# A graph, attention and mixture-of-experts layer: v's projection taken out of the tile loop, first visits without maxima, the fold inside the stage, and packed edge ranges

## The chip, the cores and the metric

One core of a Trainium2 chip runs the whole layer in one launch. The metric is the device time of an execution in microseconds (us). Three runs of the kernel before took 3229.09, 3232.04 and 3236.78 us; the median is 3232.04 us.

## The reference

```python
xn = layernorm(x)                               # x: 6250 x 512, 100000 edges src -> dst, sorted by dst
# graph attention, with self loops
h = xn @ W.T;  e = leaky(e_src[src] + e_dst[dst], 0.2)
e = exp(e - segment_max(e, dst)[dst]);  alpha = e / segment_sum(e, dst)[dst]
gnn = xn + elu(segment_sum(alpha * h[src], dst) + bias)
# linear attention, 8 heads of 64
q, k, v = relu(xn @ Wq.T), relu(xn @ Wk.T), xn @ Wv.T
attn = (k.T @ v per head) * temperature          # 64 x 64 for each head
mix = (q @ attn / clip(q . ksum, 100)) @ Wproj.T + bproj
x = x + gnn + mix
x = x + experts(layernorm(x))                    # top 2 of 8, 512 -> 256 -> 512, layernorm, gates
```

Since v is linear in xn, k.T @ v is also (k.T @ xn) @ Wv.T.

## The kernel before, in words

Nodes are worked on in 49 tiles of 128 (NT), in fp32. Edges, sorted by target, are in 816 columns of 128 (ET); the edges of a node tile span a range of columns, and a "visit" handles six columns (VT). There are 159 visits for 49 tiles: 19 for the first, two for most of the last twenty. Each engine has its own instruction queue, written out by hand, and semaphores order them; a queue runs in order, so what stands behind a wait waits too. The stages are blocks with a barrier between them.

- Setup (to about 57 us) loads weights and computes for each node tile where its edge range begins and ends (L220 to L330). It writes four words per tile to `ranges`: first column, limit, a shift (from which the visit's number is computed) and a spare.
- Norm stage (L333 to L427, 57 to 175 us): per tile, SP loads x, VectorE computes bn_stats and the normalised rows `xn` (L376) and keeps 1 + rstd and -mean x rstd in `ln_keep` (L378, L379), TensorE turns them, ScalarE copies the turned rows to `hT` and to `qT`. Four buffers each.
- Look-up stage (to 443 us): h = xn @ W.T is written to `h_rows`, and the sources' scores are gathered to edge columns.
- The stage around the change, the "maxima and projections stage" (L619 to L808, 443 to 1103 us). VectorE alone, per tile: it reads ranges for two tiles at once (`load_ranges`, L589, whose bounds are asserted at run time, L593), makes a window of node numbers (L691), and per visit writes six masked 128x128 tiles (L699) and takes two running maxima over three of them each (L704, into `top`, which GpSimd has reset to zero, L676); then it folds `top` (L707 to L711) into `by_node`. TensorE and ScalarE, per tile: k (L778), v (L782), q (L787), each evacuated by ScalarE (L753, L757, L760), then kv += v.T k for pairs of heads and ks += k.T 1 (L794, L795). GpSimd and SP, per tile: x is loaded again to `rest` (half of `fold_w`'s space), scaled by ln_keep (L668, L670), `pbias` is added (L672), and SP stores it to `res_rows` (L651). When all tiles are done, TensorE turns `by_node` (L804), VectorE takes the maxima (L715) and computes p and q of the softmax (L726 to L735), which go to DRAM.
- Fold stage (L811 to L841, 1103 to 1115 us): `wproj` is loaded, kv is scaled and masked to `abT`, and abT @ wproj becomes `fold_w` (L840, L833), `k_head` comes from ks (L830).
- Gathering stage (to 2590 us): GpSimd issues one indirect load of 128 rows of `h_rows` for every edge column (L939), into six buffers; ScalarE copies its indices (L972, once SP has seen the earlier rows land, L921) and computes the exponentials (L977, L978); VectorE makes weight matrices (L1149, L1155, L1162), TensorE multiplies them with the rows (L1052). Every engine loops over `at_tile` from first to limit in steps of six and computes the visit's number by `visit_no`. Per tile come the mix part and the sums, and GpSimd's two 128x1 operations for the next layernorm (L944, L946).
- Routing and experts (to 3230 us), which the diff does not touch.

L172 and L173 are the helper `hold`, which waits and counts up a semaphore of its own.

Of the kernel before, what the change touches and what calls it, by code (L numbers as in the profile page):

```python
# [60 lines left out]
VISIT = 65536 // VT + 1  # L61
# [81 lines left out]
def gps_layer(nc, a, out):  # L143
# [6 lines left out]
    ranges_d = dram("ranges_d", [NT, 4], I32)  # L150
    pq_rows = dram("pq_rows", [2, NP])
    res_rows = dram("res_rows", [NP, D])
    xf_rows = dram("xf_rows", [NP + 2 * P, D + NE])

    with ExitStack() as whole:
# [33 lines left out]
        ranges = sb(graph, "ranges", [1, NT * 4], I32)  # L189
# [3 lines left out]
        with ExitStack() as sc:  # L193
# [5 lines left out]
            ln_keep = sb(sc, "ln_keep", [P, NT, 2])  # L199
# [14 lines left out]
            rout_i = lin_i[0:NT, 0:4]  # L214
# [5 lines left out]
            with ps:  # L220
# [3 lines left out]
                with nc.Block() as block:  # L224
                    @block.sync
                    def _(sp):
# [13 lines left out]
                        sp.wait_ge(ints, 23)  # L240
# [19 lines left out]
                    def _(dve):  # L260
# [51 lines left out]
                        step.done(nc.vector.scalar_tensor_tensor(rout[:, 2:3], off_ps[0:NT, 0:1], float(VT), rout[:, 0:1],  # L312
                                                                 ALU.mult, ALU.subtract))
                        step.done(nc.vector.scalar_tensor_tensor(rout[:, 3:4], rout[:, 1:2], float(VT), rout[:, 0:1],
                                                                 ALU.mult, ALU.add))
                        step.settle()
                        step.done(nc.vector.tensor_scalar(rout[:, 1:2], rout[:, 3:4], float(1 - VT), None, ALU.add))
                        step.settle()
                        step.done(nc.vector.tensor_copy(rout_i, rout[:]))
# [4 lines left out]
            with pj:  # L324
# [9 lines left out]
                with ExitStack() as nm:  # L334
# [4 lines left out]
                    x_in = [sem(f"x_in{s}") for s in range(XR)]  # L339
                    x_free, bn_ready, mv_ready, rstd_ready, xn_ready, T_done, xnT_ready, xnT_kept, e_done, e_kept, ln_kept = (psem("n_" + n) for n in (  # L340
                        "x_free", "bn_ready", "mv_ready", "rstd_ready", "xn_ready", "T_done", "xnT_ready", "xnT_kept", "e_done", "e_kept", "ln_kept"))
                    with nc.Block() as block:
                        @block.sync
                        def _(sp):
                            sp.sem_inc(xn_ready, XR)
                            for t, s, i in tiles(sp, NT, XR):
                                sp.wait_ge(xn_ready, t + 1)
                                sp.dma_start(xb[s][:], a["x"][ds(t * P, P), :]).then_inc(x_in[s], 16)

                        @block.gpsimd  # L350
                        def _(pool):
                            for t, s, i in tiles(pool, NT, XR):
                                pool.wait_ge(mv_ready, t + 1)
                                pool.wait_ge(ln_kept, t + 1)
# [5 lines left out]
                        def _(dve):  # L360
                            dve.sem_inc(ln_kept, XR)
                            dve.sem_inc(T_done, XR)
                            for now, back in lagged(dve, NT, 1, 1, XR):
                                if now:
                                    t, s, i = now
                                    dve.wait_ge(ln_kept, t + 1)
# [4 lines left out]
                                if back:  # L371
# [239 lines left out]
            with ExitStack() as pk:  # L611
# [25 lines left out]
                with nc.Block() as block:  # L637
# [21 lines left out]
                    def _(pool):  # L659
                        nc.gpsimd.memset(zb[:], 0.0).then_inc(zeroed, 1)  # L660
                        for s in (0, 1):
                            nc.gpsimd.memset(top[s][:], 0.0).then_inc(top_clear, 1)
# [1044 lines left out]
```

## Time and profile before

| | before |
|---|---|
| runs, us | 3229.09, 3232.04, 3236.78 |
| profiled execution, us | 3231.72 |
| its span, us | 3229.9 |
| TensorE busy | 2757.8 us (85%) |
| VectorE busy | 2126.7 us (66%) |
| GpSimd busy | 1774.0 us (55%) |
| ScalarE busy | 1474.6 us (46%) |
| mean granted TensorE clock | 0.967 |

The profiled execution lies 0.3 us under the median of the runs. Engines: PE is TensorE's matmul, PEld its weight load, DVE VectorE, ACT ScalarE, POOL GpSimd, SP SyncE; a q behind a name is the engine's sequencer, which waits, branches and computes registers. In a timeline, successive instructions of one line are merged into a row (x6), which begins with the start of the first and the time from there to the end of the last; in brackets stands the idle time before it and what ended it. A matmul in fp32 is two records.

### The profile page before, as it was taken

Reading aid. Unit: us, or ns where it says so; the run is one execution under the profiler, and the core shown is the slowest. Engines: PE = TensorE matmul, PEld = TensorE weight load, DVE = VectorE, ACT = ScalarE, POOL = GpSimd, SP = SyncE. Lnnn points to the kernel's source line nnn. Section 1 sums busy time; section 2 is a strip of 40 time slices with the busy share of each in tenths; the row PEclk is TensorE's granted clock in tenths of the full one; section 3 lists DMA queues with packets and bytes.
Section 4 is the critical chain, followed back from the end, with each engine's and each line's share of the span. In section 5 each row is a group of like instructions: output and inputs, shape, how many; then the busy total and the mean of one; then the engine's idle time right before and its main releaser. Section 6 shows DMA issues by size and latency. Waiting matters only on the chain. (4 is left out here: it accounts for less than half of the span.)

```text
span 3229.9 us, 70400 instructions
## 1 busy us (share of the span) xinstructions
PE 2757.8 (85%) x12906; PEld 1543.7 (48%) x12907; DVE 2126.7 (66%) x5521; ACT 1474.6 (46%) x3850; POOL 1774.0 (55%) x1847
## 2 busy tenths in 40 slices
PE   4979989999999288888888888889999837888885
PEld 4955556666766122223333333334444325666653
DVE  4547788877777545555556665666666665777776
ACT  2545531111111055555556555565565524555553
POOL 1335531122223177777676666666666645777775
PEclk9999999999999699999999999999999957999998
DMA  4335520011111167666677666766776663666665
GB/s 168 99 107 163 162 78 20 32 39 44 47 52 52 40 200 202 202 204 201 210 208 216 210 203 210 220 214 214 215 221 215 207 237 67 109 108 112 109 108 78
DMA packets 203017, 468.47 MB, mean 145 GB/s; under 512 B 43201, under 2 KB 55860, under 8 KB 201687
## 3 DMA queue, kind: packets, MB, share of 16 engines
q0 software_dynamic: 100592, 320.33, 37.1%
q1 hardware_dynamic: 102375, 147.59, 14.3%
q8 instruction: 17, 0.28, 0.0%
q14 instruction: 33, 0.27, 0.0%
HBM read 387.27 MB, written 80.43 MB: 145 GB/s over the span
## 5 line engine op out<-in xcount | busy, mean ns | idle before, releaser
L939 POOL DMA_INDIRECT rows<-h_rows,idx x954 | 945.1, 991 | 485.8 <-issue 252.9
L1052 PE MATMUL acc_ps<-rows,W 128*128 128x512 f32 x1908 | 985.9, 624 | 179.1 <-DMA rows<-h_rows,idx 160.7
L1052 PEld LDWEIGHTS acc_ps<-rows,W 128*128 128x128 f32 x1908 | 304.5, 189 | 800.3 <-issue 533.8
L977 ACT ACTIVATE e_pos<-pqb,es_col 128x128 f32<-128x128 f32 x954 | 372.9, 391 | 155.4 <-issue 89.4
L1155 DVE SCALAR_TENSOR_TENSOR W<-window,dst_col,e_top 128x128 f32<-128x128 f32 x954 | 296.5, 349 | 217.5 <-PE acc_ps L1052 216.0
L978 ACT ACTIVATE e_neg<-pqb,es_col 128x128 f32<-128x128 f32 x954 | 368.0, 386 | 0.0
L699 DVE TENSOR_SCALAR masked<-p_window,dst_col,hi_col 128x128 f32<-128x128 f32 x954 | 281.5, 365 | 43.6 <-DVE p_window L691 41.4
L1149 DVE TENSOR_TENSOR e_top<-e_pos,e_neg 128x384 f32<-128x384 f32 x318 | 172.3, 554 | 191.6 <-ACT e_neg L978 170.6
L972 ACT COPY idx<-src_col 128x2 int32 x477 | 87.5, 188 | 456.1 <-SPq L921 454.1
L676 POOL MEMSET top<- 128x768 f32 x48 | 35.4, 738 | 471.6 <-DVE folded L707 471.6
L1572 PE MATMUL hid_ps<-xsT,w_now 128*128 128x128 f32 x1680 | 215.6, 282 | 67.8 <-issue 60.9
L1572 PEld LDWEIGHTS hid_ps<-xsT,w_now 128*128 128x128 f32 x1680 | 198.3, 194 | 89.7 <-issue 80.7
L1538 POOL DMA_INDIRECT out<-y,idx_add x105 | 196.7, 1873 | 77.9 <-DMA out<-y,idx_add 62.2
L480 POOL TENSOR_SCALAR hot<-lo_row,cst 128x1024 bf16<-128x1024 bf16 x51 | 145.0, 2843 | 107.4 <-PE row_ps L511 99.9
L1582 PE MATMUL o_ps<-w,hidT 128*128 x420 | 199.7, 598 | 0.6 <-ACT hidT L1606 0.6
L787 PEld LDWEIGHTS q_ps<-pxnT,wqkv 128*128 128x128 f32 x1568 | 182.8, 192 | 23.4 <-issue 23.4
L1618 ACT ACTIVATE zn<-z,zrn 128x512 f32<-128x512 f32 x105 | 85.5, 814 | 215.0 <-DVE zrn L1643 215.0
L778 PE MATMUL k_ps<-wqkv,pxnT 128*128 128x512 f32 x392 | 183.1, 610 | 0.0
L787 PE MATMUL q_ps<-pxnT,wqkv 128*128 128x128 f32 x1568 | 183.0, 275 | 0.0
L521 PE MATMUL h_ps<-wg,hxnT 128*128 128x512 f32 x392 | 182.2, 608 | 0.0
L1090 PE MATMUL a_y_ps<-fold_w,qd 128*128 128x512 f32 x392 | 179.9, 602 | 0.0
L782 PE MATMUL v_ps<-wqkv,pxnT 128*128 128x512 f32 x392 | 176.2, 592 | 0.0
(258 smaller groups left out, 4369.8 us busy)
## 6 DMA issues: line engine op xcount, KB each, us to landing
lo_row<-src_lo SPq DMA_DIRECT2D x102, 256.0 KB, 3.3
rows<-h_rows,idx POOLq DMA_INDIRECT x954, 3.8
xb<-in_x SPq DMA_DIRECT2D x49, 256.0 KB, 2.6
h_rows<-hb SPq DMA_DIRECT2D x49, 256.0 KB, 2.1
fold_w<-in_x SPq DMA_DIRECT2D x49, 256.0 KB, 2.6
res_rows<-fold_w SPq DMA_DIRECT2D x49, 256.0 KB, 2.0
a_own<-h_rows SPq DMA_DIRECT2D x49, 256.0 KB, 2.7
a_xr<-res_rows SPq DMA_DIRECT2D x49, 256.0 KB, 3.1
```

What stands on the lines that cost most here:

```text
L521: last = nc.tensor.matmul(h_ps[s][:], hT[s][:, c, :], wg[:, c, :], start=(c == 0), stop=(c == KC - 1))
L699: put = nc.vector.tensor_scalar(masked[:, j, :], window[:], dst_col[:, ds(at_tile + j, 1)], hi_col[:, ds(at_tile + j, 1)], ALU.is_equal, A ...
L778: last = nc.tensor.matmul(k_ps[:], xnT[s][:, c, :], wqkv[:, c, D:2 * D], start=(c == 0), stop=(c == KC - 1))
L787: last = nc.tensor.matmul(q_ps[:, j * P:(j + 1) * P], wqkv[:, c, j * P:(j + 1) * P], xnT[s][:, c, :], start=(c == 0), stop=(c == KC - 1))
L939: nc.gpsimd.indirect_dma_start(G[j][:], None, h_rows, bass.IndirectOffsetOnAxis(ap=idx[:, j:j + 1], axis=0)).then_inc(row_in[j], 16)
L977: nc.scalar.activation(e_pos[:, half, j, :], pqb[s][:, 0, :], ACT.Exp, bias=es_col[:, ds(at_tile + (half * HT + j), 1)])
L978: last = nc.scalar.activation(e_neg[:, half, j, :], pqb[s][:, 1, :], ACT.Exp, bias=es2_col[:, ds(at_tile + (half * HT + j), 1)])
L1052: nc.tensor.matmul(acc_ps[s][:], W[:, j, :], G[j][:], start=(opens and j == 0), stop=(j == VT - 1), skip_group_check=True).then_inc(row_us ...
L1155: nc.vector.scalar_tensor_tensor(W[:, j, :], window[:], dst_col[:, ds(at_tile + j, 1)], e_top[:, half, j % HT, :], ALU.is_equal, ALU.min). ...
L1538: nc.gpsimd.indirect_dma_start(out, bass.IndirectOffsetOnAxis(ap=idx_add[b // IG][:, b % IG:b % IG + 1], axis=0), y[s][:], None, compute_o ...
L1572: last = nc.tensor.matmul(hid_ps[s][:, f * P:(f + 1) * P], w1_now[s][:, c, f * P:(f + 1) * P], rowsT[s][:, c, :], start=(c == 0), stop=(c ...
L1582: last = nc.tensor.matmul(o_ps[s][:], hidT[s][:, f, :], w2[:, ds(e, 1), f, :].rearrange("p o d -> p (o d)"), start=(f == 0), stop=(f == FC ...
```

## The change

Five edits. (1) The norm stage also stores the normalised rows to `xn_rows`, and `ln_keep` goes. (2) In the maxima and projections stage v's projection, its copy and the kv and ks products go; TensorE accumulates instead four 128x512 products of normalised rows (read back to `normed`) with k (`n_ps`), and GpSimd sums k over the tiles (`k_sum`) and forms rest as x + normed + pbias. (3) A tile's first visit writes its masked columns directly to `top`, which is one tile now and no longer reset. (4) The fold runs inside the stage once the tile loop of TensorE has ended; ScalarE and GpSimd do its copies. (5) A tile's range is two words (first column and number of visits in one word, visits before it in another); loops run over visit numbers, and the column is computed from them (`tile_of`, with an assertion), on VectorE and ScalarE alone.

```diff
-VISIT = 65536 // VT + 1
+AT_BITS = 10
@@ norm stage
+                                if back4:
+                                    t, s, i = back4
+                                    sp.wait_ge(xn_ready, t + 1 + XR)
+                                    sp.dma_start(xn_rows[ds(t * P, P), :], xn[s][:]).then_inc(xn_out[s], 16)
...
+                                    dve.wait_ge(xn_out[s], 16 * i + 16)
                                     nc.vector.tensor_scalar(xn[s][:], xb[s][:], mv[s][:, 0:1], sd[s][:, 1:2],
                                                             ALU.subtract, ALU.mult).then_inc(xn_ready, 1)
-                                    nc.vector.tensor_scalar(ln_keep[:, ds(t, 1), 0], sd[s][:, 1:2], 1.0, None, ALU.add)
-                                    nc.vector.scalar_tensor_tensor(ln_keep[:, ds(t, 1), 1], mv[s][:, 0:1], -1.0, sd[s][:, 1:2],
-                                                                   ALU.mult, ALU.mult).then_inc(ln_kept, 1)
@@ ranges
-                _, found = nc.values_load_multi_w_load_instructions(ranges[:, ds(4 * t, 4 * n - 1)], [eng.engine], min_val=-ET, max_val=NT * ET,
-                return [(nc.s_assert_within(found[4 * k], 0, ET - 2 * VT), nc.s_assert_within(found[4 * k + 1], VT + 1, ET - VT + 1),
-                         nc.s_assert_within(found[4 * k + 2], -ET, NT * ET)) for k in range(n)]
+                _, found = nc.values_load_multi_w_load_instructions(ranges[:, ds(2 * t, n + 1)], [eng.engine], min_val=0, max_val=max(ET // VT + 1 << AT_BITS, NT * ET),
+                out, visits_to = [], nc.s_assert_within(eng.snap(found[1] & 0xFFFF), 0, NT * (ET // VT))
+                for k in range(n):
+                    first = nc.s_assert_within(eng.snap(found[2 * k] & ((1 << AT_BITS) - 1)), 0, ET - 2 * VT)
+                    count = nc.s_assert_within(eng.snap(found[2 * k] >> AT_BITS), 2, ET // VT)
+                    out.append((first, visits_to, nc.s_assert_within(eng.snap((visits_to + count) & 0xFFFF), 2, NT * (ET // VT))))
+                    visits_to = out[-1][2]
+            def tile_of(eng, first, start):
+                offset = eng.snap(first - start * VT)
+                return lambda v: nc.s_assert_within(eng.snap(v * VT + offset), 0, ET - VT)
@@ maxima and projections stage, SP
+                                sp.wait_ge(n_done, t + 1)
+                                sp.dma_start(normed[s][:], xn_rows[ds(t * P, P), :]).then_inc(xn_in[s], 16)
...
+                        sp.wait_ge(q_ready, NT + 2)
+                        sp.dma_start(wproj, a["wproj"]).then_inc(wproj_in, 16)
@@ GpSimd
-                            nc.gpsimd.tensor_copy(ln_now[:], ln_keep[:, ds(t, 1), :].rearrange("p o k -> p (o k)")).then_inc(rest_step, 1)
-                            nc.gpsimd.tensor_scalar(rest[s][:], rest[s][:], ln_now[:, 0:1], ln_now[:, 1:2], ALU.mult, ALU.add).then_inc(rest_step, 1)
+                            pool.wait_ge(xn_in[s], 16 * i + 16)
+                            nc.gpsimd.tensor_tensor(rest[s][:], rest[s][:], normed[s][:], ALU.add).then_inc(rest_step, 1)
                             nc.gpsimd.tensor_tensor(rest[s][:], rest[s][:], pbias[:], ALU.add).then_inc(rest_ready, 1)
-                                hold(pool, fold_step, 3 * t + 1)
-                                nc.gpsimd.memset(top[s][:], 0.0).then_inc(top_clear, 1)
+                            pool.wait_ge(kb_ready, t + 3)
+                            pool.wait_ge(ks_added, t + 2)
+                            nc.gpsimd.tensor_tensor(k_sum[:], k_sum[:], kb[s][:], ALU.add).then_inc(ks_added, 1)
@@ VectorE
-                            hold(dve, top_clear, t + 1)
-                            with dve.Fori(first, limit, VT) as at_tile:
-                                v = dve.snap((((at_tile + shift) & 0xFFFF) * VISIT) >> 16)
+                            for h in (0, 1):
+                                for j in range(h * HT, h * HT + HT):
+                                    put = nc.vector.tensor_scalar(top[:, j, :], window[:], dst_col[:, ds(first + j, 1)], hi_col[:, ds(first + j, 1)],
+                                                                   ALU.is_equal, ALU.mult)
+                                put.then_inc(topped, 1)
+                            dve.sem_inc(half_ready, 2)
+                            tile_at = tile_of(dve, first, start)
+                            with dve.Fori(start + 1, stop) as v:
+                                at_tile = tile_at(v)
@@ ScalarE
                             act.wait_ge(k_done, t + 1)
-                            act.wait_ge(kv_done, t + 1)
+                            act.wait_ge(n_done, t + 1)
+                            act.wait_ge(ks_added, t + 1)
                             nc.scalar.activation(kb[s][:], k_ps[:], ACT.Relu).then_inc(kb_ready, 1)
-                            nc.scalar.copy(vb[s][:], v_ps[:]).then_inc(vb_ready, 1)
...
+                            nc.scalar.copy(by_dim[:, c, :], n_ps[c][:]).then_inc(n_copied, 1)
...
+                            nc.scalar.copy(fold_w[:, c, :], n_ps[c][:]).then_inc(folded_in, 1)
@@ TensorE
-                                last = nc.tensor.matmul(v_ps[:], xnT[s][:, c, :], wqkv[:, c, 2 * D:3 * D], start=(c == 0), stop=(c == KC - 1))
+                            pe.wait_ge(xn_in[s], 16 * i + 16)
                             pe.wait_ge(kb_ready, t + 3)
                             for c in range(KC):
-                                nc.tensor.matmul(kv_ps[:, cs], vb[s][:, cs], kb[s][:, cs], start=False, stop=False, skip_group_check=True)
-                                last = nc.tensor.matmul(ks_ps[:, c:c + 1], kb[s][:, cs], C["ones"], start=False, stop=False, skip_group_check=True)
+                                last = nc.tensor.matmul(n_ps[c][:], normed[s][:, c * P:(c + 1) * P], kb[s][:], start=False, stop=False, skip_group_check=True)
+                            last.then_inc(n_done, 1)
...
+                                last = nc.tensor.matmul(k_ps[:, cs], wqkv[:, k, 2 * D + c * P:2 * D + (c + 1) * P], by_dim[:, k, cs],
+                                                        start=(k == 0), stop=(k == KC - 1))
+                            nc.tensor.matmul(n_ps[c][:], abT[:, c, :], wproj[:, c, :], start=True, stop=True).then_inc(fold_done, 1)
@@ the fold stage of its own goes; gathering stage, all engines (GpSimd's shown)
-                            with pool.Fori(first, limit, VT) as at_tile:
-                                v = visit_no(pool, at_tile, shift)
+                            with pool.Fori(start, stop) as v:
```

## Rows read from the trace of the kernel before

**Rows 1.** The page: totals of each engine.

```profile
PE 2757.8 (85%) x12906; PEld 1543.7 (48%) x12907; DVE 2126.7 (66%) x5521; ACT 1474.6 (46%) x3850; POOL 1774.0 (55%) x1847
```

**Rows 2.** Windows: busy of PE, PEld, DVE, ACT, POOL; clock, DMA share, GB/s.

```profile
57.00:175.00 118.00, 117.44 (x574) 117.35 (x574) 66.97 (x228) 68.84 (x193) 35.60 (x90) 1.00 0.32 96
...
443.00:1050.00 607.00, 602.93 (x3140) 413.00 (x3140) 474.83 (x1391) 112.23 (x196) 137.84 (x187) 0.99 0.12 40
1050.00:1087.00 37.00, 0.09 (x1) 0.09 (x2) 27.94 (x79) 0.00 (x0) 9.28 (x13) 0.52 0.12 43
...
1115.00:2590.00 1475.00, 1291.23 (x3570) 513.64 (x3571) 873.83 (x2204) 837.08 (x2709) 1011.47 (x1048) 0.99 0.69 208
```

**Rows 3.** Timeline from the maxima's end through the fold stage.

```profile
1086.91 10.34 PE L804 MATMUL turn_ps<-cst,by_node 128*128 128x128 f32 x49 [39.68 <-DVE by_node L711]
...
1103.20 0.36 SPq L820 DMA_DIRECT2D wproj<-in_wproj  x1
...
1115.14 0.34 SPq L886 DMA_DIRECT2D router<-in_router  x1
```

**Rows 4.** Timeline of TensorE, one tile.

```profile
704.43 3.68 PE L778 MATMUL k_ps<-wqkv,pxnT 128*128 128x512 f32 x8
707.95 3.60 PE L782 MATMUL v_ps<-wqkv,pxnT 128*128 128x512 f32 x8
...
714.95 0.39 PE L794 MATMUL kv_ps<-kb,fold_w 128*128 128x128 f32 x2
...
716.65 0.68 PE L778 MATMUL k_ps<-wqkv,pxnT 128*128 128x512 f32 x1
```

**Rows 5.** Timeline of VectorE, two tiles of two visits.

```profile
840.25 0.29 DVE L691 TENSOR_SCALAR p_window<-cst 128x128 f32<-128x128 f32 x1 [2.79 <-issue]
841.39 1.63 DVE L699 TENSOR_SCALAR masked<-p_window,dst_col,hi_col 128x128 f32<-128x128 f32 x6 [0.85 <-DVE p_window L691]
842.93 1.02 DVE L704 TENSOR_TENSOR top<-top,masked 128x384 f32<-128x384 f32 x2
843.98 1.63 DVE L699 TENSOR_SCALAR masked<-p_window,dst_col,hi_col 128x128 f32<-128x128 f32 x6
...
848.36 0.29 DVE L691 TENSOR_SCALAR p_window<-cst 128x128 f32<-128x128 f32 x1 [0.26 <-DVE by_node L711]
849.49 2.52 DVE L699 TENSOR_SCALAR masked<-p_window,dst_col,hi_col 128x128 f32<-128x128 f32 x6 [0.84 <-DVE p_window L691]
```

**Rows 6.** Register work by line: ns min/median/max; the last is of L699's writes.

```profile
L591 DVEq TENSOR_LOAD <-ranges x53: 743/1032/1306, 444.1 to 2561.7; - x53
...
L593 DVEq FUSED_REGOPS  x196: 183/190/216, 445.4 to 2562.8; - x196
L593 DVEq SEQ_ASSERT  x196: 23/23/41, 445.7 to 2563.0; - x196
...
L172 DVEq FUSED_REGOPS  x427: 51/98/124, 201.6 to 3189.5; - x143
...
L699 DVE TENSOR_SCALAR masked<-p_window,dst_col,hi_col x954: 329/341/1291, 448.0 to 1084.1; 128x128 f32<-128x128 f32 x191
```

**Rows 7.** Timelines of GpSimd in the same stage.

```profile
449.78 1.56 POOL L670 TENSOR_SCALAR fold_w<-fold_w,ln_now 128x512 f32<-128x512 f32 x1 [0.22 <-POOL ln_now L668]
...
849.37 1.27 POOL L672 TENSOR_TENSOR fold_w<-fold_w,pbias 128x512 f32<-128x512 f32 x1
```

**Rows 8.** Groups by line in the stage: busy us, mean ns | idle before.

```profile
L699 DVE TENSOR_SCALAR masked<-p_window,dst_col,hi_col 128x128 f32<-128x128 f32 x954 | 281.5, 365 | 43.6 <-DVE p_window L691 41.4
...
L670 POOL TENSOR_SCALAR fold_w<-fold_w,ln_now 128x512 f32<-128x512 f32 x49 | 39.5, 806 | 10.5 <-POOL ln_now L668 10.5
```

**Rows 9.** DMA issues of the norm stage.

```profile
xb<-in_x SPq DMA_DIRECT2D x42, 256.0 KB, 2.6
```

**Rows 10.** Timeline of GpSimd in the gathering stage.

```profile
1507.48 0.95 POOL L939 DMA_INDIRECT rows<-h_rows,idx  x1 [0.30 <-PE acc_ps L1052]
...
2321.85 1.01 POOL L939 DMA_INDIRECT rows<-h_rows,idx  x1 [2.50 <-PE acc_ps L1052]
```

More of the change, by code:

```diff
@@ L60 @@
 assert LC % 2 == 0 and NT <= LC and LT * NT <= D
[L61 removed]
+AT_BITS = 10
+assert ET <= 1 << AT_BITS and ET // VT << AT_BITS < 1 << 24
 def const_layout():
@@ L622, in gps_layer @@
                 kb = [sb(pk, f"kb{s}", [P, D]) for s in (0, 1)]
-                vb = [fold_w[:, s, :] for s in (0, 1)]
+                normed = [fold_w[:, s, :] for s in (0, 1)]
                 rest = [fold_w[:, 2 + s, :] for s in (0, 1)]
+                k_sum = sb(pk, "k_sum", [P, D])
+                ks_sb = sb(pk, "ks_sb", [P, KC])
+                apart = sb(pk, "apart", [P, KC, P])
+                wproj, by_dim = wqkv[:, :, 0:D], wqkv[:, :, D:2 * D]
+                abT = kb[0][:].rearrange("p (c k) -> p c k", c=KC)
@@ L660, in _ @@
                         nc.gpsimd.memset(zb[:], 0.0).then_inc(zeroed, 1)
-                        for s in (0, 1):
-                            nc.gpsimd.memset(top[s][:], 0.0).then_inc(top_clear, 1)
+                        nc.gpsimd.memset(k_sum[:], 0.0).then_inc(ks_added, 2)
                         pool.wait_ge(pb_in, 16)
@@ L687, in _ @@
                         for t, s, i in tiles(dve):
-                            first, limit, shift = range_of(t)
+                            first, start, stop = range_of(t)
                             if not isinstance(t, int) or t > 0:
@@ new lines, in _ @@
+                            last.then_inc(n_done, 1)
+                        for c in range(KC):
+                            nc.tensor.matmul(n_ps[c][:], zb[:, 0:P], zb[:], start=False, stop=True, skip_group_check=True).then_inc(n_closed, 1)
+                        pe.wait_ge(ks_added, NT + 2)
+                        pe.wait_ge(q_ready, NT + 2)
+                        for c in range(KC):
+                            last = nc.tensor.matmul(q_ps[:, c:c + 1], k_sum[:, c * P:(c + 1) * P], C["ones"], start=True, stop=True)
@@ L964, in _ @@
                             hold(act, pq_in[s], 32 * i + 32)
-                            first, limit, shift = range_of(t)
-                            with act.Fori(first, limit, VT) as at_tile:
-                                v = visit_no(act, at_tile, shift)
+                            first, start, stop = range_of(t)
+                            tile_at = tile_of(act, first, start)
+                            with act.Fori(start, stop) as v:
+                                at_tile = tile_at(v)
                                 def indices(p):
@@ L1062, in _ @@
                             t, s, i = now
-                            first, limit, shift = range_of(t)
+                            first, start, stop = range_of(t)
                             pe.wait_ge(mixed_ready, t + 1)
-                            visit(visit_no(pe, first, shift), s, True)
+                            visit(start, s, True)
                         if back:
@@ L1075, in _ @@
                                 denominators(t + 4)
-                            with pe.Fori(first + VT, limit, VT) as at_tile:
-                                visit(visit_no(pe, at_tile, shift), s, False)
+                            with pe.Fori(start + 1, stop) as v:
+                                visit(v, s, False)
                         if back5:
@@ L1188, in _ @@
                             t, s, i = now
-                            with dve.Fori(first + VT, limit, VT) as at_tile:
-                                visit(visit_no(dve, at_tile, shift), at_tile, False)
-                            last = visit_no(dve, limit - 1, shift)
-                            hold(dve, summed, last + 2)
+                            tile_at = tile_of(dve, first, start)
+                            with dve.Fori(start + 1, stop) as v:
+                                visit(v, tile_at(v), False)
+                            hold(dve, summed, stop + 1)
                             nc.vector.tensor_tensor(w_sum[:, 0:HT, :], w_sum[:, 0:HT, :], w_sum[:, HT:VT, :], ALU.add).then_inc(half_summed, 1)
```

171 lines of the change are left out of this document (78 added, 93 removed).

## The prediction, written before the change was run

> **What bounds the kernel now.** I read the page's totals first [rows 1]: no engine is busy all through, so I cut the span into stages [rows 2]. The stage that the diff rewrites runs from 443 us to 1103 us. Up to 1050 us TensorE is busy 603 of 607 us, and one would take it for the bound. But from 1050 to 1087 us TensorE does nothing (0.09 us) while VectorE still works, and TensorE's first transpose waits 39.68 us for `by_node` [rows 3]. So two independent chains run side by side, TensorE with ScalarE (projections) and VectorE alone (edge maxima), and VectorE's is the longer by 40 us. TensorE's tile takes 12.22 us (704.43 to 716.65) [rows 4]; VectorE's takes 8.11 us for two visits (840.25 to 848.36), and where a pair's ranges are read ahead of the window VectorE idles 2.79 us instead of 0.26, so a read costs 2.5 us [rows 5]. A visit is 2.59 us (841.39 to 843.98). There are 159 visits (L699's 954 instructions by six), 49 tiles, 24 such reads inside the loop. Then come 16 us of transposes and small steps and 12 us of a fold stage of its own, which begins with the load of `wproj` [rows 3]. The gathering stage takes 1475 us [rows 2]; in its full tiles GpSimd issues a gather every 1.25 us (0.95 and a gap of 0.30) [rows 10].
>
> **v's projection.** TensorE loses v and kv with ks (714.95 to 716.65, 1.70 us). v is four products of 128x512, eight records like k's, which take 3.52 us (704.43 to 707.95); the four new products have that shape too, 3.5 us [rows 4]. So they cancel, and 12.22 - 1.70 = 10.5 us are left, 83 us less over 49 tiles. All of it is hidden: TensorE already ends 40 us before VectorE. It now ends near 447 + 49 x 10.5 = 962 us, the folding (16 small products, four copies, `wproj`) near 990 us; the cover is VectorE's loop, and without it the folding would cost some 20 us. ScalarE has 112 us of work in 607 [rows 2]; the four activations of v go, the fold's copies come, nobody waits.
>
> **The fold stage** goes: 1103.20 to 1115.14 us [rows 3], **-12.0**.
>
> **First visits without maxima (VectorE).** Before, from the window's start to the second visit are 840.25 to 843.98, 3.73 us [rows 5]. After: the window, then the queue no longer passes the wait for cleared tiles, the loop's MOVE, its variable, the visit number (a FUSED_REGOPS of 98 ns [rows 6]); I take 0.59 of the 1.14 us off, so 0.55; six writes of 0.257 us (a sixth of 842.93 less 841.39) 1.54; then the loop's entry with its own register work, of which I let 0.31 us show. 2.40 us, so 1.33 less per tile, **-65** (bounds -50 and -80).
>
> **Loop visits.** The visit number goes, and `tile_of` comes with an assertion: FUSED_REGOPS 190 and SEQ_ASSERT 23 ns on VectorE [rows 6]. A visit's first write already follows the last maximum without slack (843.98 against 843.95 [rows 5]), so it shows: I take +0.26 us in 61 visits (159 less two per tile), **+16** (0 to 25).
>
> **Packed ranges.** TENSOR_LOAD takes 1032 ns for seven words and 743 for three (the last tile's, the shortest) [rows 6]: -0.29. But four assertions per pair become seven, 0.27 us each with their spacing: +0.81, and seven mask, shift and add steps of 0.03 to 0.1 us come: +0.5. +1.0 per pair, 24 pairs, **+24** (0 to +35) on VectorE.
>
> **What GpSimd does beside it.** This is the term that decides. GpSimd's `pbias` add, 128x512 with two inputs in SBUF, takes 1.27 us. At 848.36's tile it starts at 849.37, and VectorE's six masks take 2.52 us instead of 1.63 [rows 5, 7]. Where it falls in VectorE's wait for ranges nothing is lost: L699's mean is 365 ns [rows 8] against a median of 341 ns [rows 6], 24 ns x 954 = 22.9 us, some 25 hits of 0.90 us: today a reset of `top` ties GpSimd to VectorE's tile, and its one add per tile falls half of the time on the ranges. After, the resets and ln_now's copy and the tensor_scalar L670 go, and per tile come three such adds: rest+normed, +pbias, k_sum+kb, tied to TensorE's tile. VectorE's other streams, `top` and `folded`, have two SBUF inputs too: at 449.78 L670 takes 1.56 us instead of its mean of 0.81 while maxima run [rows 7, 8], so these two kinds do exclude each other as well. Only the reads of ranges can swallow an add whole: 2.8 + 1.0 = 3.8 us x 24 = 91 of about 600 us; the other waits of a tile are 0.25 us, shorter than an add. I take that 8 in 10 of 147 adds hit, a little under the 85% that this leaves: 147 x 0.8 x 0.90 = **+106**, less the **-22.9** of today. Bounds: only masks are held, 954 x 0.257 = 245 of 600 us, 0.41 x 147 x 0.90 = 54; every add hits, 132.
>
> The Trainium skill (SBUF — State Buffer, Who interferes with whom) says that a VectorE instruction in a two-port mode and a GpSimd instruction exclude each other for the whole instruction, and that VectorE instructions with two SBUF inputs contend with GpSimd instructions that read SBUF. The masks in the trace agree (0.90 us lost of 1.27); that a maximum of VectorE waits for an add of GpSimd no row shows. By the rule the sum keeps its 106, without its second half it has 54.
>
> Waits added: GpSimd waits for kb before k_sum, and behind that stand the next tile's rest and SP's store to `res_rows`; TensorE waits for `normed`, SP for n_done, ScalarE for ks_added. GpSimd needs 3 x 1.27 us of 10.5, a load lands in 2.6 us [rows 9] and is issued two tiles ahead: covered, 0. SP issues two loads and a store per tile: DMA share 0.12 in this stage [rows 2].
>
> **Norm stage.** SP stores every tile of normalised rows: 49 more issues, and the share of 0.32 [rows 2] doubles. TensorE is busy 117.4 of 118 us, loads run four tiles (8 us) ahead of a 2.6 us landing [rows 9]; VectorE loses two operations of 0.15 us that bind nothing. The last store lands about when ScalarE ends: **+1** (0 to +6). The setup's ranges save one step: 0.
>
> **Gathering stage.** In full tiles GpSimd's gaps are 0.30 us with or without register work [rows 10], so a shorter visit number brings nothing. Where ranges are read it waits 2.50 us [rows 10], and ScalarE, which gives it its indices, reads them too. I let these reads grow by 0.8 us, a little less than VectorE's [rows 6]: 24 x 0.8 = 19, less 4 for visit numbers: **+15** (-10 to +35).
>
> **Sum.** -12 - 65 + 16 + 24 + 106 - 22.9 + 1 + 15 = +62. The profiled execution took 3231.7 us (span 3229.9), 0.3 us under the median of the runs, so 3294 us.
>
> **Rivals.** (a) The adds collide little: the loads' rhythm puts them into VectorE's idle time, or only a third hit. The price falls by the row to today's 23, and the rest counts: 3294 - 83 = 3211 us, faster. The point from which it decides is 49 hits of 147, where the other terms' -44 are used up. For it: half of today's adds cost nothing. Against: those sit in the ranges by a tie that goes. Chance 0.20. (b) Every add hits and the ranges' reads cost their upper bounds: +26 +11 +20, 3351; with masks alone held it is 3242, still slower. Chances 0.15 and 0.20. (c) The change does what it says and TensorE was the bound: 83 + 12 us less, 3137 us. TensorE's 40 us wait speaks against it; 0.02. My forecast's own case has 0.43.
>
> A measurement of this kernel can tell 0.2% (6.5 us) from no change. Slower comes from the forecast, (b) and the masks-only case, 0.78, less what their lower ends lose to no change; faster from (a) and (c), 0.20, most of it kept: faster 0.20, same 0.05, slower 0.75. The range leaves out (c), the end of (a) and (b)'s upper end: 3210 to 3335.
>
> **What would show it.** Right: TensorE's tile near 10.5 us, its loop ending near 962 us and a wait for `by_node` of over 100 us; masks and maxima with records of 1.2 us, up to a hundred; first transpose near 1130 to 1145 us; a `p_window` wait of about 3.8 us at pairs; no stage between the small steps and the gathers. Wrong: the mean of the write into `top` and `masked` near 0.34 us, the first transpose before 1060 us, or a gathering stage more than 35 us off 1475.

## The result, and the profile of the changed kernel

The changed kernel takes 3299.14 us (median of 8 runs, 3296.90 to 3302.83); the kernel before, run beside it on the same chip, takes 3234.28 us (8 runs, 3229.09 to 3242.69). The ratio is **1.020**, with a 95% interval of 1.0189 to 1.0212: slower, by 65 us. The profiled execution took 3298.95 us with a span of 3297.2 us; 3294 had been forecast. Beside the experiments the kernel before took 3227 to 3228 us, so their times are compared through the ratio to it, and traces stage by stage.

First the windows of the changed kernel (columns as in [rows 2]), cut where its stages change:

```profile
57.00:175.00 118.00, 118.00 (x579) 118.00 (x578) 63.06 (x139) 70.09 (x193) 35.90 (x92) 1.00 0.66 208
...
444.00:960.00 516.00, 515.47 (x2357) 325.33 (x2358) 423.58 (x949) 83.43 (x147) 200.52 (x150) 0.99 0.25 76
960.00:1153.00 193.00, 10.83 (x52) 7.65 (x52) 131.77 (x421) 6.35 (x17) 1.70 (x4) 0.53 0.01 5
```

TensorE is busy up to 960 us, does 11 us of work in the next 193 and waits. GpSimd works 200 us in the first of the two windows; before, it had 138 up to 1050 us [rows 2]. The timeline of TensorE at the loop's end:

```profile
959.92 1.03 PE L837 MATMUL n_ps<-zb 1*128 1x512 bf16 x4
960.88 1.05 PE L841 MATMUL q_ps<-cst,k_sum 128*128 128x1 f32 x8
962.50 5.23 PE L847 MATMUL k_ps<-wqkv 128*128 128x128 f32 x32 [0.57 <-ACT wqkv L792]
968.82 3.67 PE L853 MATMUL n_ps<-wqkv,kb 128*128 128x512 f32 x8 [1.09 <-POOL kb L701]
1153.67 3.47 PE L859 MATMUL turn_ps<-cst,by_node 128*128 128x128 f32 x16 [181.18 <-DVE by_node L741]
```

The folding is done by 972.5 us, and the first transpose waits 181 us for VectorE's `by_node`, where it waited 40 [rows 3]. It starts at 1153.67 instead of 1086.91: 66.8 us later, as much as the whole loss; what follows nearly cancels. Behind it, transposes and small steps up to the gathering stage's first load take 15.7 instead of 28.2 us (no fold stage, -12.6); from there to the first gather it is 15.1 instead of 12.4 (+2.7); first to last gather 1463.9 instead of 1451.9 (+12.0); the rest is 1.6 shorter. Together +67.3, the difference of the spans.

So VectorE's loop has to be read. Its groups and GpSimd's in the changed kernel, from 444 to 1153 us (columns as in [rows 8]):

```profile
L730 DVE TENSOR_SCALAR masked<-p_window,dst_col,hi_col 128x128 f32<-128x128 f32 x660 | 245.5, 441 | 30.1 <-DVE top L735 22.6 <-DVE top L720 7.5
L735 DVE TENSOR_TENSOR top<-top,masked 128x384 f32<-128x384 f32 x220 | 117.2, 572 | 0.0
L720 DVE TENSOR_SCALAR top<-p_window,dst_col,hi_col 128x128 f32<-128x128 f32 x294 | 104.4, 426 | 12.4 <-DVE p_window L716 12.4
L698 POOL TENSOR_TENSOR k_sum<-k_sum,kb 128x512 f32<-128x512 f32 x49 | 70.3, 1434 | 304.2 <-ACT kb L783 304.2
L693 POOL TENSOR_TENSOR fold_w<-fold_w 128x512 f32<-128x512 f32 x49 | 66.1, 1348 | 0.0
L695 POOL TENSOR_TENSOR fold_w<-fold_w,pbias 128x512 f32<-128x512 f32 x49 | 63.6, 1299 | 3.8
...
L737 DVE TENSOR_TENSOR folded<-top 128x384 f32<-128x384 f32 x49 | 32.6, 666 | 7.2
L739 DVE TENSOR_TENSOR folded<-folded 128x128 f32<-128x128 f32 x49 | 22.9, 468 | 1.7
L741 DVE TENSOR_TENSOR by_node<-folded 128x128 f32 x48 | 22.9, 478 | 11.8 <-DVE folded L739 11.8
L716 DVE TENSOR_SCALAR p_window<-cst 128x128 f32<-128x128 f32 x49 | 19.0, 388 | 90.4 <-issue 84.3 <-DVE by_node L741 6.1
```

The same writes that took 365 ns on average [rows 8] take 441 and 426, with a median of 341 ns still, which is what an undisturbed one takes. Summed over all instructions of the loop, what exceeds each line's median is 124.7 us; it was 23 before. I call this the **held time**. One tile shows how it arises, VectorE's timeline first, then GpSimd's of the same stretch:

```profile
849.10 0.29 DVE L716 TENSOR_SCALAR p_window<-cst 128x128 f32<-128x128 f32 x1 [3.57 <-issue]
849.64 4.33 DVE L720 TENSOR_SCALAR top<-p_window,dst_col,hi_col 128x128 f32<-128x128 f32 x6 [0.26 <-DVE p_window L716]
853.90 1.62 DVE L730 TENSOR_SCALAR masked<-p_window,dst_col,hi_col 128x128 f32<-128x128 f32 x6
```

```profile
849.29 1.27 POOL L698 TENSOR_TENSOR k_sum<-k_sum,kb 128x512 f32<-128x512 f32 x1 [6.60 <-ACT kb L783]
850.51 1.27 POOL L693 TENSOR_TENSOR fold_w<-fold_w 128x512 f32<-128x512 f32 x1
851.86 1.27 POOL L695 TENSOR_TENSOR fold_w<-fold_w,pbias 128x512 f32<-128x512 f32 x1
```

Six writes take 4.33 instead of 1.63 us, 2.70 more, under three adds that follow one another. When TensorE's loop is over, there are no adds, and VectorE's tiles are undisturbed; the tile from the window at 1064.82 to the next one is the model for what is left of the other terms:

```profile
1064.82 0.29 DVE L716 TENSOR_SCALAR p_window<-cst 128x128 f32<-128x128 f32 x1 [3.57 <-issue]
1065.36 1.63 DVE L720 TENSOR_SCALAR top<-p_window,dst_col,hi_col 128x128 f32<-128x128 f32 x6 [0.26 <-DVE p_window L716]
1067.19 1.62 DVE L730 TENSOR_SCALAR masked<-p_window,dst_col,hi_col 128x128 f32<-128x128 f32 x6 [0.21 <-DVE top L720]
...
1071.58 0.29 DVE L716 TENSOR_SCALAR p_window<-cst 128x128 f32<-128x128 f32 x1 [0.26 <-DVE by_node L741]
```

From window to window 6.76 us where it was 8.11 [rows 5]; a read of ranges makes the window wait 3.57 us instead of 2.79 [rows 5].

### The profile page after: what moved, and what is told of

Read it like the earlier page. It is cut to its first block and busy times, and to the rows that moved or that the text cites. A ratio compares the mean times of both kernels' runs of the same rounds, so it can differ in the third digit from the quotient of the medians.

```text
span 3297.2 us, 68921 instructions
## 1 busy us (share of the span) xinstructions
PE 2679.0 (81%) x12166; PEld 1462.2 (44%) x12167; DVE 2169.5 (66%) x5312; ACT 1448.1 (44%) x3818; POOL 1829.6 (55%) x1802
## 5 line engine op out<-in xcount | busy, mean ns | idle before, releaser
L730 DVE TENSOR_SCALAR masked<-p_window,dst_col,hi_col 128x128 f32<-128x128 f32 x660 | 245.5, 441 | 30.1 <-DVE top L735 22.6
L698 POOL TENSOR_TENSOR k_sum<-k_sum,kb 128x512 f32<-128x512 f32 x49 | 70.3, 1434 | 304.2 <-ACT kb L783 304.2
L834 PE MATMUL n_ps<-kb,fold_w 128*128 128x512 f32 x392 | 176.3, 593 | 0.0
```

Source lines behind the costliest of these rows:

```text
L730: put = nc.vector.tensor_scalar(masked[:, j, :], window[:], dst_col[:, ds(at_tile + j, 1)], hi_col[:, ds(at_tile + j, 1)], ALU.is_equal, A ...
```

## Experiments

The theory: the adds of GpSimd hold VectorE, some 0.85 us each, and that alone turns a gain into a loss. Rivals: the register work of ranges and visits is the loss; or the extra loads and stores are. The first four runs start from the changed kernel.

### No adds on GpSimd

```diff
-nc.gpsimd.tensor_tensor(rest[s][:], rest[s][:], normed[s][:], ALU.add).then_inc(rest_step, 1)
+pool.sem_inc(rest_step, 1)
...
-nc.gpsimd.tensor_tensor(rest[s][:], rest[s][:], pbias[:], ALU.add).then_inc(rest_ready, 1)
+pool.sem_inc(rest_ready, 1)
...
-nc.gpsimd.tensor_tensor(k_sum[:], k_sum[:], kb[s][:], ALU.add).then_inc(ks_added, 1)
+pool.sem_inc(ks_added, 1)
```

> The changed kernel without GpSimd's three adds per tile (rest+normed, +pbias, k_sum+kb); their semaphores are still counted, so all else keeps its order. It leaves out these adds, so the residual rows and the column sums of k are not those of the reference. My theory, that each add that meets VectorE holds it for 0.85 to 0.90 us: the instructions of VectorE in excess of their undisturbed time sum to 125 us in the changed kernel's trace, and they go: 3299 - 125 = 3174 us, the first transpose near 1029 us (if TensorE's loop, which ends near 960 us, stays hidden), mean of the write into masked 0.34 us instead of 0.44. Rival 1, the loop got slower by its register work and the packed ranges and the adds only coincide with it: at most 20 us less, about 3280 us. Rival 2, it is the two loads and one store per tile beside it that hold VectorE: they stay here, so also about 3299 us.

Measured: 3178.69 us, ratio 0.9848 (0.983 to 0.9866), so 3.5% or 114 us less than with the adds. First transpose at 1037.57 us, 116.1 earlier. The groups of its loop:

```profile
L730 DVE TENSOR_SCALAR masked<-p_window,dst_col,hi_col 128x128 f32<-128x128 f32 x660 | 179.5, 342 | 32.8 <-DVE top L735 23.2 <-DVE top L720 9.5
...
L720 DVE TENSOR_SCALAR top<-p_window,dst_col,hi_col 128x128 f32<-128x128 f32 x294 | 80.3, 345 | 12.4 <-DVE p_window L716 12.4
L716 DVE TENSOR_SCALAR p_window<-cst 128x128 f32<-128x128 f32 x49 | 14.0, 287 | 93.8 <-issue 87.6 <-DVE by_node L741 6.1
```

Every write is back at its median, with all loads and stores still there, so the transfers as a cause fall. Of the 124.7 us held, 116.1 came back. The other 8.6 us had been free: while VectorE is held its queue goes on with register work, and the waits before the writes into `masked` and the windows, 30.1 + 90.4 us with the adds, are 32.8 + 93.8 without, which shows 6.1 us of it. The changed kernel minus its adds is 1.5% faster than the kernel before: rival "register work" falls too as the main cause.

### A copy in place of the sum of k

```diff
-nc.gpsimd.tensor_tensor(k_sum[:], k_sum[:], kb[s][:], ALU.add).then_inc(ks_added, 1)
+nc.gpsimd.tensor_copy(k_sum[:], kb[s][:]).then_inc(ks_added, 1)
```

The two waits before it go through `hold`.

> The changed kernel with k_sum+kb made a copy of kb into k_sum: still a GpSimd instruction over 128x512 per tile, but with one input. It leaves out the sum of k over the tiles. If only two-input instructions of GpSimd hold VectorE: a third of the adds go, 49 x 0.85 = 42 us, 3299 - 42 = 3257 us. If any GpSimd instruction does, by its length: the copy is shorter than the add's 1.27 us (before, a one-input instruction of this shape took 0.81 us on average, with waits in it), so a copy that meets VectorE costs some 0.5 us, 25 of 42 us stay, about 3282 us. In both cases the copy's own records lengthen if VectorE excludes it.

Measured: 3263.16 us, ratio 1.0105 (1.0086 to 1.0124). By the total one would choose the first theory (3257 against 3282). But the total holds noise of the gathering stage, whose code is the same in this kernel, the changed one, the one without adds and the next one: first to last gather takes 1457.3, 1463.9, 1455.6 and 1459.2 us in their traces. The disputed stage speaks for itself: first transpose at 1130.03, 23.6 us earlier, not 42; held time 101.3 us. What the whole add is worth the next run measures, 37.1 us. So the 49 copies keep about 37.1 - 23.6 = 13.5 us, some 0.28 each; the next run changes TensorE's pace too, so this price is rough. The copy's record:

```profile
L698 POOL COPY k_sum<-kb x49: 611/622/1577, 453.1 to 954.2; 128x512 f32<-128x512 f32 x49
```

A copy of 0.62 us costs some 0.28, an add of 1.27 us 0.79 (116.1 us over 147 adds): one input costs VectorE time as well. That only two-input instructions do so is refuted; of what was expected of the copies, 25 us, about half is there. The wait goes the other way too: 14 of the 49 copies have records of 0.72 to 1.58 us, and 13 of these overlap a maximum of VectorE.

### Column sums of k on TensorE

```diff
-nc.gpsimd.tensor_tensor(k_sum[:], k_sum[:], kb[s][:], ALU.add).then_inc(ks_added, 1)
+for c in range(KC):
+    last = nc.tensor.matmul(turn_ps[1][:, c:c + 1], kb[s][:, c * P:(c + 1) * P], C["ones"], start=False, stop=False, skip_group_check=True)
```

> The changed kernel with the column sums of k made by TensorE again: four products of a column of kb with a column of ones per tile, and no k_sum add on GpSimd. Theory: 49 x 0.85 = 42 us less on VectorE, 3257 us; TensorE's tile grows from 10.44 us by four small products of 0.1 to 0.2 us, its loop ends near 1000 instead of 960 us at most, still hidden. Rival, the adds' price is not one by one (fewer adds, fewer collisions only where two would have fallen into one maximum): 30 us or less. Rival 2, the cost sits in the ranges and assertions: no change.

Measured: 3254.67 us, ratio 1.0083 (1.0064 to 1.0101), 38 us less than the changed kernel. First transpose at 1116.60, 37.1 earlier; TensorE's tile 11.33 instead of 10.44 us, hidden. The price is close to additive: three adds 116 us, one 37.

### No runtime assertions

```diff
-first = nc.s_assert_within(eng.snap(found[2 * k] & ((1 << AT_BITS) - 1)), 0, ET - 2 * VT)
+first = nc.s_assert_within(eng.snap(found[2 * k] & ((1 << AT_BITS) - 1)), 0, ET - 2 * VT,
+                           skip_runtime_bounds_check_because="computed from the same ranges on the chip")
```

and so for the other three kinds in the reads and for `tile_of`.

> The changed kernel without the runtime assertions on the ranges and visit numbers. One range read has seven of them. If they cost what their records show (0.19 + 0.02 us for a two-sided one, 0.05 for a one-sided one), a read gets shorter by about 0.8 us: 24 x 0.8 = 19 us, and a loop visit by 0.2 us: 61 x 0.2 = 12 us on VectorE, together 31 us; the gathering stage, whose reads have them too, gives some 10 to 20 us back. So 3299 - 31 - 15 = 3253 us, with the reads then offering less room to GpSimd's adds (up to 24 x 0.2 x 0.85 = 4 us the other way). Rival, the assertions hide behind the load of the ranges and behind other work: under 10 us in all, 3290 us or more.

Measured: 3216.23 us, ratio 0.9962 (0.9947 to 0.9977): 2.4% or 77 us less than the changed kernel, where 46 had been forecast. The window's group shows why:

```profile
L716 DVE TENSOR_SCALAR p_window<-cst 128x128 f32<-128x128 f32 x49 | 17.1, 350 | 35.5 <-issue 25.9 <-DVE by_node L741 9.6
```

The idle time that ends by issue before the windows is 25.9 us, against 84.3 in the changed kernel: 58 us over 24 reads, 2.4 us each, not 0.8. A read now makes the window wait 1.37 us, of which the load of the ranges is 0.75. Without the assertions the masks, shifts and adds have no records before the window either: that an asserted value has to stand in a register of its own, and is otherwise folded into a later step, is my reading of this. In the loop the wait before the writes into `masked` falls from 30.1 to 11.6 us. Held time rose to 139.9 us: all 147 adds now meet a lengthened instruction, where 140 did, since they find fewer idle moments. The first transpose is 56.9 us earlier; first to last gather takes 1443.6 us, 20 less.

Of the other four runs two start from the kernel before, and two build better versions of the changed one.

### First visits alone, on the kernel before

```diff
-                            hold(dve, top_clear, t + 1)
-                            with dve.Fori(first, limit, VT) as at_tile:
+                            for h in (0, 1):
+                                for j in range(h * HT, h * HT + HT):
+                                    put = nc.vector.tensor_scalar(top[s][:, j, :], window[:], dst_col[:, ds(first + j, 1)], hi_col[:, ds(first + j, 1)],
+                                                                   ALU.is_equal, ALU.mult)
+                                put.then_inc(topped, 1)
+                            dve.sem_inc(half_ready, 2)
+                            with dve.Fori(first + VT, limit, VT) as at_tile:
...
-                                hold(pool, fold_step, 3 * t + 1)
-                                nc.gpsimd.memset(top[s][:], 0.0).then_inc(top_clear, 1)
```

> The kernel before with one part of the change alone: the first visit of a tile writes top itself (six writes, no maxima), and GpSimd's resets of top go, and with them its tie to VectorE's tile; v, the ranges, the fold stage and the residual stay as they were. VectorE saves 1.35 us per tile, 66 us; the pbias adds (49) lose their place beside the reads and cost 49 x 0.85 = 42 instead of 23 us, +19. So VectorE would end 47 us earlier, near 1040 us; but TensorE's loop, which the edit leaves at 12.23 us a tile, ends at 1050 us, so it binds in its turn: first transpose near 1051 us, 36 us less than before, ratio 0.989. Rival: GpSimd's one-input operation (49 of 0.8 us), freed as well, now holds VectorE too, 49 x 0.4 = 20 us more: VectorE ends near 1060 us, ratio 0.992.

Measured: 3188.52 us, ratio 0.9872 (0.9842 to 0.9901), and the bound is near where it was expected (1046.59 us, expected 1051). Window of its stage, and VectorE's timeline of an undisturbed tile:

```profile
444.00:1050.00 606.00, 604.88 (x3158) 414.83 (x3158) 492.93 (x1374) 111.58 (x195) 133.91 (x148) 1.00 0.13 43
```

```profile
867.95 0.29 DVE L686 TENSOR_SCALAR p_window<-cst 128x128 f32<-128x128 f32 x1 [2.83 <-issue]
868.49 1.63 DVE L690 TENSOR_SCALAR top<-p_window,dst_col,hi_col 128x128 f32<-128x128 f32 x6 [0.25 <-DVE p_window L686]
870.03 1.62 DVE L699 TENSOR_SCALAR masked<-p_window,dst_col,hi_col 128x128 f32<-128x128 f32 x6
...
874.41 0.29 DVE L686 TENSOR_SCALAR p_window<-cst 128x128 f32<-128x128 f32 x1 [0.26 <-DVE by_node L711]
```

TensorE is busy 604.88 of 606 us and the first transpose, at 1046.59, waits 0.58 us for `by_node`: the two chains end together. A tile of two visits takes 6.46 us: the first visit saves **1.65 us**, and the changed kernel's 6.76 has 0.30 us of a loop visit's new register work in it. In tiles of three visits it is 9.05 against 9.66, twice 0.30. Held time is 62 us: 39 of it in 41 instructions that overlap an add alone (0.95 us each), 12 in 40 that overlap GpSimd's one-input operation alone (0.30 us each), which lost its tie too, and 10 beside both. The rival was right that the one-input operations hold VectorE; but VectorE still ends at 1046.5 us, 0.5 us behind TensorE's loop, and not at 1060.

### Adds beside the reads, and few of them

```diff
+hold(pool, reading, i + 1)
+pool.wait_ge(rest_step, 4 * i + 2 * n + 1)
+for s in range(n):
+    nc.gpsimd.tensor_tensor(rest[s][:], rest[s][:], pbias[:], ALU.add).then_inc(rest_ready, 1)
...
+if s == 0:
+    dve.sem_inc(reading, 1)
```

on top of the column sums on TensorE. The first lines are GpSimd's, per pair of tiles, behind rest = x * ln_now[0] + ln_now[1] made as in the kernel before; the last two are VectorE's, ahead of the pair's read. ScalarE issues the load of `normed`.

> The changed kernel with GpSimd's work cut and placed: column sums of k on TensorE, rest made as before (one operation with one input, then +pbias), and the two +pbias adds of a pair wait for VectorE's read of that pair's ranges, whose idle time of 3.57 us holds 2 x 1.27 us. If the place decides: the held time falls from 125 us to nearly none and the first transpose comes near 1040 us, as without any adds (1038 us there); the one-input operations may cost 0 to 20 us. Ratio to the kernel before 0.985 to 0.991. Rival: an add holds VectorE wherever it stands (through its queue, or by delaying the read): 98 x 0.4 us and more stay, ratio 0.997 or above.

Measured: 3203.15 us, ratio 0.9921 (0.9897 to 0.9944), just outside the 0.985 to 0.991 that was expected. First transpose 1057.98, where 1040 was expected and 1037.57 is the time without any adds. GpSimd's two adds of a pair, and VectorE's next window:

```profile
739.53 2.49 POOL L705 TENSOR_TENSOR fold_w<-fold_w,pbias 128x512 f32<-128x512 f32 x2 [10.86 <-DVEq L99]
```

```profile
742.74 0.28 DVE L729 TENSOR_SCALAR p_window<-cst 128x128 f32<-128x128 f32 x1 [3.63 <-issue]
```

They run from 739.53 to 742.02, inside the 3.63 us in which VectorE has nothing to do. Of the 49 adds 47 meet no lengthened instruction of VectorE; 13 of the 16 us of held time lie beside the one-input operations. The windows wait 0.36 instead of 0.26 us behind the new semaphore, but the idle time of the whole loop is 160 us in both kernels. The place of an add decides what it costs; that an add costs something wherever it stands is refuted.

The first transpose is not VectorE's time here. TensorE around it, VectorE's last `by_node` and the load of `wproj`:

```profile
1052.91 5.23 PE L867 MATMUL n_ps<-wqkv,kb 128*128 128x512 f32 x8 [39.94 <-DMA wqkv<-in_wproj]
1057.98 1.04 PE L874 MATMUL turn_ps<-cst,by_node 128*128 128x128 f32 x8
```

```profile
1052.00 0.29 DVE L754 TENSOR_TENSOR by_node<-folded 128x128 f32<-128x128 f32 x1
```

```profile
1047.32 0.68 SPq L682 DMA_DIRECT2D wqkv<-in_wproj  x1
```

VectorE is done at 1052.3 us, 14.8 later than without any adds (1037.5), which is the difference in held time, 16.5 against 1.7. The other 5.7 us are TensorE's: its last products of the folding wait for `wproj`, whose load stands in SP's queue behind the last store to `res_rows`, which waits for the last add (1043.98 us), which waits for VectorE's last read. The tie that places the adds delays this load with them.

### The same without assertions

> The same without the assertions on ranges and visits. A read's idle time is then 1.37 us and hides one of the two adds only, 24 x 1.3 = 31 us of held time. VectorE alone would end near 1000 to 1020 us, but TensorE's tile is 11.33 us with the column sums on it, its loop ends near 1005 us and the folding after it near 1035 us: the bound changes sides and the first transpose comes near 1035 us. With 20 us less in the gathering stage (as the run without assertions showed): 3157 us, ratio 0.978. Rival, VectorE stays the bound because the adds now hit masks: first transpose above 1045 us, ratio 0.982 or more.

Measured: **3142.11 us, ratio 0.9729** (0.9708 to 0.975), the fastest kernel here; 0.978 was expected. First transpose at 1017.56, earlier than the 1035 expected, and the bound did change sides. TensorE around the end of its loop:

```profile
1004.91 1.03 PE L855 MATMUL n_ps<-zb 1*128 1x512 bf16 x4
1005.79 0.16 PE L856 MATMUL turn_ps<-zb 1*128 1x4 bf16 x1
1007.50 5.47 PE L861 MATMUL k_ps<-wqkv 128*128 128x128 f32 x32 [1.55 <-ACT wqkv L807]
1014.05 3.67 PE L867 MATMUL n_ps<-wqkv,kb 128*128 128x512 f32 x8 [1.08 <-POOL kb L712]
1017.56 1.04 PE L874 MATMUL turn_ps<-cst,by_node 128*128 128x128 f32 x8
```

VectorE's last `by_node` is done at 1001.6 us, TensorE's loop at 1005.9, and the folding takes 12 us, not the 30 that I had put behind it. 26 of the 49 adds hit, as a read now leaves only 1.47 us; with 31 us held in all VectorE still ends 4 us before TensorE.

### The kernel before without assertions

```diff
-nc.s_assert_within(found[4 * k], 0, ET - 2 * VT)
+nc.s_assert_within(found[4 * k], 0, ET - 2 * VT, skip_runtime_bounds_check_because="computed from the same ranges on the chip")
```

and so for the other two of a tile.

> The kernel before without the runtime assertions on its ranges, four per pair. Each is 0.19 + 0.02 us in the queue's records and 0.27 us with its spacing: a read idles 2.79 - 1.1 = 1.7 us, 24 x 1.1 = 26 us less on VectorE, of which the pbias adds, that sat in the reads' idle time, may take back up to 10; some 10 us less in the gathering stage. Ratio 0.989 to 0.992. Taken with the changed kernel without assertions (0.9962) it gives what the change costs when neither has them: about +0.6%, against +2.0% with them. Rival: the assertions were cheap before, and the 75 us that the changed kernel lost with them came from the packed form's own register work: ratio 0.997 or more.

Measured: 3199.72 us, ratio 0.9906 (0.9882 to 0.993), as expected. Its windows idle 41.1 us by issue, where the kernel before has 66.8 and the changed kernel 84.3:

```profile
L691 DVE TENSOR_SCALAR p_window<-cst 128x128 f32<-128x128 f32 x49 | 26.0, 531 | 48.3 <-issue 41.1 <-DVE by_node L711 7.1
```

Part of what is won returns as held time: the adds, 26 of which met a lengthened instruction in the kernel before, now all 49 do (the window's mean is 531 ns; 36 us held instead of 23). With assertions in neither, the change costs 0.9962 / 0.9906, +0.6%; with them in both, +2.0%. So 1.4%, some 46 us of the loss of 65, hang on the assertions that the packed ranges and `tile_of` bring, and some 93 (116 - 23) on the adds; together that is more than the loss, as the first visits and the fold stage save time. Without the adds the changed kernel is 1.5% faster than the kernel before; with assertions in neither it is still slower.

## Why the prediction held, step by step

**The bound.** Two chains side by side, VectorE's the longer: shown. TensorE's tile is 10.44 us (10.5 forecast), its loop ends at 960 (962), the wait for `by_node` is 181 us (over 100). Rival (c), TensorE as the bound, falls.

**The adds**, the term that decides, were 106 us in the forecast less today's 22.9. Measured: 124.7 us held, 116 by the run without them, and 23 before. The price of a hit was right (124.7 us over the 140 adds that meet a lengthened instruction is 0.89 us; 0.90 forecast), the share was not: 140 of 147 hit, not 8 in 10. The step that failed is the 91 of 600 us of reads that can swallow an add. The adds come at TensorE's pace and stop at 960 us, and only 13 of the 24 reads lie before that: 13 x 3.57 = 46 of 513 us, 9%. Rival (a), few hits, falls, and so does "masks alone", which had 54 us for the writes: some 95 us of the held time lie in writes and windows, and 28 in maxima and folds, which have two inputs. Only five maxima are held, with records of some 1.6 us where 0.55 is the median, as this row of the changed kernel shows in its maximum (ns min/median/max):

```profile
L735 DVE TENSOR_TENSOR top<-top,masked x220: 539/548/1636, 456.9 to 1151.6; 128x384 f32<-128x384 f32 x110
```

More often it is the add that waits: 29 of the 147 have records longer than 1.33 us, and 25 of these begin beside a maximum or a fold. Such an add then still meets the writes behind, which the forecast's shares of time left out.

The Trainium skill (SBUF — State Buffer, Who interferes with whom) says that a VectorE instruction with two SBUF inputs contends with a GpSimd instruction that reads SBUF. The traces agree: maxima are held by 1.07 to 1.09 us beside an add, and the one-input copies, which lengthen beside maxima, fit "reads SBUF" rather than "has two inputs".

**First visits and loop visits.** Forecast -65 and +16, -49 together; by the first visits alone they are 49 x 1.65 = -81 and 110 x 0.30 = +33, -48. The sum was right by luck: two errors cancel, each just outside its bounds (-80, +25). The steps: I let 0.31 us of loop entry stand against the first visit, which belongs to the loop visit; and I counted 61 loop visits as "159 less two per tile", where a tile has one first visit: 110.

**Packed ranges.** +24 forecast (1.0 per pair), measured 3.57 against 2.79 us, +0.8 x 24 = +19. The forecast counted assertions and the register steps that come with them. My later expectation for the run without assertions took the assertions' own records only, 0.8 us per read, and missed 1.6 of 2.4 us.

**Norm stage and stores.** VectorE's first window is at 447.92 instead of 446.88, +1.0 (forecast +1). The doubled DMA share, 0.66 against 0.32 [rows 2], costs no more. **Waits added** (`normed`, ScalarE on ks_added) cost nothing: TensorE's tile is 10.44 us, and it is busy 515.5 of 516 us.

The loop's ledger: 1.0 - 81 + 33 + 19 + 116 - 23 = +65; measured +66.8. The 23 are held time in the trace of the kernel before; no run measures what it would gain without its adds.

**The fold stage** gave -12.6 (-12.0). **Start of the gathering**, +2.7 us, was not in the sum: the first read of ranges there is not hidden. **Gathering**, +15 forecast, +12.0 in the one pair of traces. Taking all traces with the same code in this stage, the five with the packed ranges lie between 1455.6 and 1464.4 (mean 1460.1) and the two of the other kind at 1451.9 and 1450.8: +9, of which assertions make half (+4.2 where neither side has them, 1443.6 and 1444.7 against 1440.0).

Sum: +62 forecast, +67.2 in the traces, +65 in the medians. The direction was right for the reason given; what stood too low, the share of hits, was offset by the smaller terms of the ranges and the gathering and by the 8.6 us that VectorE's queue does while it is held. That 3294 came within 5 us of the measured time is in part luck of this kind.

## What to carry to other kernels

Work moved to an idle engine is not free if its instructions hold those of the engine that sets the end: count them by their length, and look where they fall, since an add costs some 0.9 us beside VectorE's writes and nothing beside its reads of ranges. A tie that puts them there also delays what stands behind them in other queues, as the load of `wproj` showed. Before taking over a rewrite whole, time its parts alone: one of this one's parts gave 1.3% that the rest of it lost again. And register work in front of a loop is a cost like any other, which shows as idle time that ends by "issue"; an assertion there can cost more than its own records.

## What was not expected of the hardware

- One GpSimd copy of 128x512 (0.62 us, one input) cost VectorE some 0.28 us, and a one-input operation (from 0.77 us) held it for 0.30; an add (1.27 us) for 0.9 to 0.95 where it met a lengthened instruction. GpSimd's records themselves lengthen, up to 2.28 us for the sum of k, mostly beside a maximum or a fold that VectorE had begun. The 48 resets of `top` in the kernel before, which only write (0.74 us), overlapped 96 two-input instructions of VectorE (`folded`, `by_node`) and lengthened none; the adds lengthen the same two kinds, from 292 to 468 and 478 ns in the mean.
- While an instruction of VectorE is held, its queue goes on: 8.6 of 124.7 us of held time were free in this way.
- Seven assertions in a read of ranges, with the values they keep, took 2.4 us of VectorE's idle time; the load of the ranges itself took 0.75. Of the two lines with two-sided ones, this is the costlier, in the changed kernel:

```profile
L602 DVEq FUSED_REGOPS  x98: 235/257/277, 445.8 to 2631.2; - x98
L602 DVEq SEQ_ASSERT  x98: 23/23/23, 446.1 to 2631.5; - x98
```

- The time from first to last gather varied by 9 us between kernels with the same code in that stage, while the stages ahead of VectorE's first window repeated within 1 us (447.9 to 448.8 us): effects below that size there can't be read from one trace.
